# Last two batches: the third layer's mask and clip as one VectorE pass with limit tiles, and the last batch's fourth-layer operands in the ring

### Which function is being tuned?

```python
# third layer: softmax over chunks of 128 keys
scores = jnp.einsum('bhnd,bhjcd->bhnjc', q, kc) / jnp.sqrt(Dh)
scores = jnp.clip(scores, -10.0, 10.0)
scores = jnp.where(mask == 0, -10.0, scores)
attn = softmax(scores, axis=-1)
# fourth layer: softmax over all 1024 keys
scores = jnp.einsum('bhnd,bhmd->bhnm', q, k) / jnp.sqrt(HD)
scores = jnp.where(adj[None, None] == 0, -jnp.inf, scores)
attn = softmax(scores, axis=-1)
```

### What does the change do?

In batches 6 and 7 the third layer's scores have no mask matmul. A tile of limits, e^10 where there is an edge and e^-10 where there is none, is made once by ScalarE, stored, and loaded unit by unit into the buffers of `edges`; one VectorE instruction takes the maximum with e^-10 and the minimum with the limits, in place of the GpSimd clip. The operands of batch 7's fourth layer go into ring buffers, which are free after the last matmul of layers one and two, and its maxima and fourth layer have due times 100 us earlier.

```diff
+LAST_AHEAD = 100.0
+LATE = (6, 7)
+LIMITS = 4
...
-        self.maxima = b * SLOT + MAXIMA_AT
-        self.three = b * SLOT + THREE_AT
+        self.maxima = b * SLOT + MAXIMA_AT - ahead
+        self.three = b * SLOT + THREE_AT - ahead
...
+        self.in_ring = (3, B - 1)
...
+    def operands_free(layer, b):
+        if (layer, b) == seq.in_ring:
+            return [("gmm", b, 1, NT - 1), ("l1mm", b, 7)]
+        return [("sc", layer, b - 1, 2 * NT - 1, h) for h in range(4) if b]
...
-                 *(("sc", layer, b - 1, 2 * NT - 1, h) for h in range(4) if b))
+                 *operands_free(layer, b))
...
+            bound = "lim" if b in LATE else "clip"
+            if b in LATE:
+                older = seq.limit_before(b, i)
+                step(t - 8.0, ("lml", b, i), ("lmst", NT - 1), ("mul", len(seq.at) - 1, 1, NT - 1, 3),
+                     *(("lim", *older, p) for p in range(2) if older))
             for p in range(2):
-                step(t + 2.4 + p, ("clip", b, i, p), ("ex", 2, b, i, 2 * p), ("ex", 2, b, i, 2 * p + 1))
+                step(t + 2.4 + p, (bound, b, i, p), ("ex", 2, b, i, 2 * p), ("ex", 2, b, i, 2 * p + 1), when(b in LATE, "lml", b, i))
...
+        def operand(m, l, b):
+
+            if (l, b) == seq.in_ring:
+                return ring[:, 2 * m:2 * m + 2, :].rearrange("p a n -> p (a n)").bitcast(F16).rearrange("p (h n) -> p h n", h=4)
+            return (qs, ks)[m][l]
...
+                    nc.scalar.activation(pair[:, 1, :], absent[:, t, :], ACT.Exp, bias=consts[:, 4:5], scale=2.0 * CLIP)\
+                        .then_inc(s_lims, 1)
...
+                    nc.vector.scalar_tensor_tensor(tile, tile, math.exp(-CLIP), limit(b, i).unsqueeze(1).broadcast_to([P, 2, HALF]),
+                                                   ALU.max, ALU.min).then_inc(s_lim, 1)
...
-                    mm(o, ks[l][0:n_rows, h, jt * P:(jt + 1) * P], qs[l][0:n_rows, h, cols], start=True, stop=False)
-                    mm(o, identb[:, :], absent[:, jt, cols], start=False, stop=True).then_inc(s_xw, 1)
+                    masked = l == 2 and b in LATE
+                    ins = mm(o, operand(1, l, b)[0:n_rows, h, jt * P:(jt + 1) * P], operand(0, l, b)[0:n_rows, h, cols],
+                             start=True, stop=masked)
+                    if not masked:
+                        ins = mm(o, identb[:, :], absent[:, jt, cols], start=False, stop=True)
+                    ins.then_inc(s_xw, 1)
```

More of the change, by code:

```diff
@@ L56 @@
     "act": dict(pres=1.1, gev=0.92, gev1=0.5, htc=0.92, rowc=1.0, rowx=1.15, wg=0.26, rs=0.48, xtc=0.92, rho1=1.12, wg1=0.22,
-                hi=1.01, mrw=0.2, mxe=1.25, mln=0.25, u3=0.52, ex=0.49, rc=1.26, adjt=0.3, pow=2.2),
+                hi=1.01, mrw=0.2, mxe=1.25, mln=0.25, u3=0.52, ex=0.49, rc=1.26, adjt=0.3, pow=2.2, lims=1.1),
     "dve": dict(mul=1.25, hn=1.0, xadd=1.12, xadd1=1.26, stat=2.25, gam=4.34, norm=2.15, top=1.4, tau=1.28, dm=0.4,
-                vp=0.7, top1=1.3, dm1=0.25, vm1=0.65, l1=1.35, lo=1.2, vb=1.13, mxr=1.17, mrl=0.2, mto=0.1, mu=0.62, absn=0.6, abs8=0.65, eps=0.67, edm=1.2, lw=3.0),
+                vp=0.7, top1=1.3, dm1=0.25, vm1=0.65, l1=1.35, lo=1.2, vb=1.13, mxr=1.17, mrl=0.2, mto=0.1, mu=0.62, absn=0.6, abs8=0.65, eps=0.67, edm=1.2, lw=3.0, lim=1.25),
     "pool": dict(clip=1.15, ad=1.35, res=2.35),
-    "sp": dict(gx=0.5, rowd=0.5, rho=0.5, edge=0.5, adjn=0.5, absd=0.5, abl=0.5, ld=0.5, st=0.5, part=0.5, stack=1.4, mrd=1.2,
+    "sp": dict(gx=0.5, rowd=0.5, rho=0.5, edge=0.5, adjn=0.5, absd=0.5, abl=0.5, ld=0.5, st=0.5, part=0.5, stack=1.4, mrd=1.2, lmst=0.5, lml=0.5,
                eds=0.5, loads=3.0),
@@ L64 @@
 TAIL = {"pe": 0.18, "act": 0.11, "dve": 0.09, "pool": 0.05, "sp": 0.0}
-LANDING = dict(adjt=8.0, eds=3.5, loads=6.0, gx=4.0, rowd=2.5, rho=5.5, edge=4.0, adjn=4.0, absd=3.0, abl=3.0, ld=4.5, st=3.5, part=5.5, stack=3.8, mrd=2.5)
+LANDING = dict(lmst=3.5, lml=3.0, adjt=8.0, eds=3.5, loads=6.0, gx=4.0, rowd=2.5, rho=5.5, edge=4.0, adjn=4.0, absd=3.0, abl=3.0, ld=4.5, st=3.5, part=5.5, stack=3.8, mrd=2.5)
 def width(stage):
@@ L73, with __init__ @@
 class Times:
-    def __init__(self, b):
+    def __init__(self, b, last):
+        ahead = LAST_AHEAD if last else 0.0
         self.tiles = b * SLOT
@@ L103, in __init__ @@
     def __init__(self, B):
-        self.at = [Times(b) for b in range(B)]
+        self.at = [Times(b, b == B - 1) for b in range(B)]
+        self.in_ring = (3, B - 1)
         units, tiles, rows, u0, lds, xts, u3, edges, absents = [], [], [], [], {0: [], 1: [], 2: []}, [], [], [], []
@@ L131, in __init__ @@
         self.drains = [u for u in self.units if u[0] == 2]
+        self.limits = [u for u in self.drains if u[1] in LATE]
         self.drain_no = {u: k for k, u in enumerate(self.drains)}
@@ L184, in absent_before, with limit_before @@
         return self.absents[i - 2] if i >= 2 else None
+    def limit_before(self, b, i):
+        k = self.limits.index((2, b, i))
+        return self.limits[k - LIMITS][1:] if k >= LIMITS else None
     def chunk_freed_by(self, b, i):
@@ L258, in main_unit @@
             step(t + 0.6 + 0.5 * h, ("ex", layer, b, i, h), ("sc", layer, b, i, h),
-                 ("av", *seq.units[m - 2]) if m >= 2 else ("absn", NT - 1))
+                 ("av", *seq.units[m - 2]) if m >= 2 else ("absn", NT - 1), when(m == 0, "lmst", NT - 1))
         if layer == 2:
+            bound = "lim" if b in LATE else "clip"
[3 more added lines that the diff above has]
+                     *(("lim", *older, p) for p in range(2) if older))
             for p in range(2):
-                step(t + 2.4 + p, ("clip", b, i, p), ("ex", 2, b, i, 2 * p), ("ex", 2, b, i, 2 * p + 1))
-            use(t + 4.6, ("den", b, i), ("rc", 2, b, i), ("clip", b, i, 0), ("clip", b, i, 1))
+                step(t + 2.4 + p, (bound, b, i, p), ("ex", 2, b, i, 2 * p), ("ex", 2, b, i, 2 * p + 1), when(b in LATE, "lml", b, i))
+            use(t + 4.6, ("den", b, i), ("rc", 2, b, i), (bound, b, i, 0), (bound, b, i, 1))
             use(t + 5.6, ("av", 2, b, i), ("mu", 2, b, i), ("den", b, i), ("vb", 2, b))
@@ L368, in stages @@
         step(t0 + 91.7, ("mrl", b), ("mrw", b))
-        step(t0 + 92.0, ("mrd", b), ("mrl", b), *(("sc", 3, b - 1, 2 * NT - 1, h) for h in range(4) if b))
+        step(t0 + 92.0, ("mrd", b), ("mrl", b), *operands_free(3, b))
         for i in range(2 * NT):
@@ L390, in stages @@
         step(100.0 + 10.0 * it, ("pres", it), ("abs8", it))
+        step(100.0 + 8.0 * it, ("lims", it), ("abs8", it), when(it, "lmst", it - 1))
+        step(102.0 + 8.0 * it, ("lmst", it), ("lims", it))
     for i in range(4):
@@ L462, in in_turn @@
             left -= 1
-            idle_at[e] = now + WORK[e][stage[0]]
+            idle_at[e] = now + WORK[e][stage[0]] * (0.5 if stage[0] == "sc" and stage[1] == 2 and stage[2] in LATE else 1.0)
             events.append(idle_at[e])
@@ L547, in build @@
         edge_d = scratch("edge_d", [NT, P, N])
+        limit_d = scratch("limit_d", [NT, P, N])
         absent_d = scratch("absent_d", [NT, P, N], BF16)
@@ L578, in build @@
         ones = sb("ones", [P, P])
-        consts = sb("consts", [P, 4])
+        consts = sb("consts", [P, 5])
         wcat0 = sb("wcat0", [P, 2, 68])
@@ L686, in build, with limit, limit_loaded, bounded @@
         s_ed = sem("edge_made")
+        s_lims = sem("limits_made")
+        s_lmst = sem("limits_stored")
+        s_lml = [sem(f"limits_loaded{i}") for i in range(LIMITS)]
+        s_lim = sem("bounded_by_limits")
         s_set = sem("weights_ready")
         s_fin = sem("all_stored")
+        def operand(m, l, b):
+            if (l, b) == seq.in_ring:
+                return ring[:, 2 * m:2 * m + 2, :].rearrange("p a n -> p (a n)").bitcast(F16).rearrange("p (h n) -> p h n", h=4)
+            return (qs, ks)[m][l]
+        def limit(b, i):
+            k = seq.limits.index((2, b, i))
+            return edges[:, :, :].rearrange("p a n -> p (a n)")[:, k % LIMITS * HALF:(k % LIMITS + 1) * HALF]
+        def limit_loaded(b, i):
+            k = seq.limits.index((2, b, i))
+            return s_lml[k % LIMITS], 16 * (k // LIMITS + 1)
+        def bounded(b, i, p):
+            return (s_lim, nth["lim", b, i, p]) if b in LATE else (s_clip, nth["clip", b, i, p])
+        def stacked(l, b):
+            return s_stack[l], 96 * (b + 1) + (16 if (l, b) == seq.in_ring else 0)
         def slot(stage):
@@ L814, in _ @@
                     sp.dma_start(pair[:, 2 + it % 2, :].bitcast(I32), adj[it * P:(it + 1) * P, :]).then_inc(s_adjn[it % 2], 16)
+                elif name == "lmst":
+                    it, = key
+                    sp.wait_ge(s_lims, it + 1)
+                    sp.dma_start(limit_d[it, :, :], pair[:, 1, :]).then_inc(s_lmst, 16)
+                elif name == "lml":
+                    b, i = key
+                    half, jt = i // NT, i % NT
+                    sp.wait_ge(s_lmst, 16 * NT)
```

(58 more changed lines are left out.)

### Where does the old version spend its time?

The page is one execution under the profiler, slowest core; times in us unless marked ns, Lnnn a source line. Parts: engine busy times, 40 slices in busy tenths (PEclk is TensorE's granted clock), DMA queues, the critical chain, the costliest instruction groups (busy, mean ns, idle before and its releaser), DMA issues. The chain is left out here.

```text
span 2019.4 us, 30551 instructions
## 1 busy us (share of the span) xinstructions
PE 1725.2 (85%) x10360; PEld 668.7 (33%) x10360; DVE 1632.0 (81%) x2819; ACT 1169.6 (58%) x2115; POOL 544.6 (27%) x405
## 2 busy tenths in 40 slices
PE   4566779868989889998999889999989899989877
PEld 1124225323423334333433333333433343322312
DVE  7998898999999789978999799978997776265361
ACT  5011234426655666557665766557665777698685
POOL 0000234413340244204340245104340343154000
PEclk9777889989999999999999999999999999999959
DMA  8242631452254322642155313542152303210210
GB/s 306 87 148 74 187 116 63 147 171 86 68 157 150 92 60 92 183 147 69 58 157 168 86 57 104 174 137 70 47 166 97 89 16 95 74 48 17 63 52 11
DMA packets 142649, 211.43 MB, mean 105 GB/s; under 512 B 9824, under 2 KB 86112, under 8 KB 142496
## 3 DMA queue, kind: packets, MB, share of 16 engines
q1 hardware_dynamic: 141344, 205.29, 33.7%
q10 hardware_dynamic: 1152, 4.19, 0.5%
HBM read 169.22 MB, written 40.11 MB: 104 GB/s over the span
## 5 line engine op out<-in xcount | busy, mean ns | idle before, releaser
L1067 ACT ACTIVATE pair<-psX 128x512 f32<-128x512 f32 x1024 | 546.7, 600 | 249.5 <-PE psX L1525 249.0
L1162 DVE SCALAR_TENSOR_TENSOR ring<-rho,cj,edges 128x1024 f32<-128x1024 f32 x448 | 602.4, 1391 | 16.3 <-PE psX L1431 7.5
L905 POOL TENSOR_SCALAR pair<-pair 128x1024 f32<-128x1024 f32 x256 | 315.5, 1239 | 732.8 <-ACT pair L1067 732.4
L1524 PE MATMUL psX<-qs,ks 96*128 96x512 f16 (+1 forms) x1024 | 396.6, 387 | 36.1 <-ACT pair L1067 9.5
L1525 PE MATMUL psX<-absent,identb 128*128 128x512 fp8e4 x1024 | 393.5, 384 | 0.0
L1352 DVE CUSTOM_DVE_ANT_0 psX<-psX,absrow 128x1024 f32<-128x1024 f32 x256 | 309.5, 1235 | 58.4 <-PE psX L1508 58.4
L1431 PE MATMUL psX<-ring,vp 128*32 128x512 f32 x2048 | 285.4, 679 | 73.2 <-DVE ring L1162 69.9
L1043 ACT ACTIVATE psX<-psX,mcol 128x1024 f32<-128x1024 f32 x256 | 278.4, 1088 | 102.4 <-DVE mcol L1352 101.5
L1550 PE MATMUL psX<-pair,vals 128*32 128x512 f32 x2048 | 275.0, 608 | 2.4 <-ACT pair L1067 1.6
L1524 PEld LDWEIGHTS psX<-qs,ks 96*128 96x128 f16 (+1 forms) x1024 | 100.2, 98 | 394.4 <-issue 175.1
L915 POOL TENSOR_TENSOR U<-U,chunk 128x512 f32<-128x512 f32 x112 | 166.2, 1484 | 211.6 <-DVE chunk L1380 210.3
(11 more groups left out here) (143 smaller groups left out, 1578.8 us busy)
## 6 DMA issues: line engine op xcount, KB each, us to landing
edges<-edge_d SPq DMA_DIRECT2D x112, 512.0 KB, 3.4
rho<-rows_d SPq DMA_DIRECT2D x64, 512.0 KB, 4.8
absrow<-absent_d SPq DMA_DIRECT2D x64, 256.0 KB, 2.6
xb<-xs_d SPq DMA_DIRECT2D x32, 512.0 KB, 4.1
parts_d<-hilo SPq DMA_DIRECT2D x32, 512.0 KB, 3.1
xs_d<-xb SPq DMA_DIRECT2D x24, 512.0 KB, 3.2
qs<-parts_d SPq DMA_DIRECT2D x48, 256.0 KB, 4.8
ks<-parts_d SPq DMA_DIRECT2D x48, 256.0 KB, 5.9
```

The source lines that it names most:

```text
L905: nc.gpsimd.tensor_scalar(tile, tile, math.exp(CLIP), math.exp(-CLIP), ALU.min, ALU.max).then_inc(s_clip, 1)
L1067: nc.scalar.activation(pair[:, 2 * (m % 2) + h // 2, (h % 2) * HALF:(h % 2 + 1) * HALF], slot(use), ACT.Exp)\
L1162: nc.vector.scalar_tensor_tensor(g_buf(stage), rho_buf(("rho", b, h)), cj[:, b % 2, jt, h:h + 1], edge, ALU.max, ALU.mult).then_inc(s_mul, 1)
L1524: mm(o, ks[l][0:n_rows, h, jt * P:(jt + 1) * P], qs[l][0:n_rows, h, cols], start=True, stop=False)
```

### How long did it take before?

| | |
|---|---|
| median of 3 runs | 2026.35 us (2018.26 to 2029.87) |
| profiled execution | 2021.18 us, span 2019.4 us |
| TensorE busy | 1725.2 us (85%) |
| VectorE busy | 1632.0 us (81%) |
| ScalarE busy | 1169.6 us (58%) |
| GpSimd busy | 544.6 us (27%) |
| mean granted TensorE clock | 0.942 |

### What was expected?

Late in the run the limit changes by stage, with VectorE becoming the limit of both third-layer stretches. Terms of -3, +6 and -15 us were put at -12 to -15 in all, giving 2012 us, range 1988 to 2034.

### What happened to the run time?

Run time went up by 0.83%.

The changed kernel took 2041.65 us (median of 4 runs, 2040.11 to 2044.88), the kernel before beside it 2024.26 us: a ratio of 1.0083, 95% interval [1.0061, 1.0105]. It is slower by some 17 us, where about 12 us less were forecast.

The account below looks back on a forecast made before the run.

Parts of the forecast that it names:

- The case for slower: Whole kernel: both VectorE stretches pass on their overflow and the tail order delays batch 6; about 2042 us, chance 0.14.
- the VectorE overflow: Third-layer stretches of batches 6 and 7: VectorE work beyond the stretch, about 137 in 125 and 99 in 93 us.
- The tail: Batch 7's maxima start about 1890 instead of 1912, beside batch 6's fourth layer; about -15 us.
- The setup: Making and storing the limit tiles at the kernel's start; the prediction's sum had no term for it.
- Batch 6's third layer and batch 5's fourth layer behind it: 1570 to 1757 us: VectorE becomes the limit, low-priority work slides into the next stretch, TensorE has room; about -3 us.
- Batch 7's third layer: 1757 to 1850 us: VectorE and ScalarE both full and feeding one another; about +6 us.
- The rival: Third layers of batches 6 and 7: without masks TensorE idles more, its clock falls, matmuls come late; no chance given.

### Why was the prediction wrong?

**The outcome and its cause.** The kernel became slower because two new costs outweigh a gain of the forecast size. The main cost is the VectorE pass in place of GpSimd's clip: without mask matmuls and without making the limit tiles, the kernel took 2029.07 us with the bound on VectorE and 2012.36 with the clip on GpSimd, 16.7 us apart (the first also loads the limits, for which VectorE never waited in the profile). The other is the making of the limit tiles, 11 to 14 us (ratio to the kernel before 1.0066 and 1.0083 with it, in two series, and 1.0012 without); 7.5 of them went when the tiles were made later, behind weights that had been stuck behind them. The gain is that of the ring operands with the earlier due times: alone, they gave 2012.04 us against 2028.02 (ratio 0.9917 [0.9895, 0.994]), some 16 us. The removed mask matmuls were worth nothing in the total: 2029.07 without and 2030.27 with them beside the VectorE pass, 2012.36 and 2012.04 beside the clip on GpSimd. That is -16 + 17 + 11 to 14 + 0, or +12 to +15; measured were +17 and, in the second series, +13 us. These kernels lead from the one before to the changed one, a part at a time, so that the steps add up to the whole by construction: they say where the cost lies and are no second proof of its size.

The Trainium skill, "Perfetto Trace Analysis", section "Optimizing Scalar/DVE Operations", says that when VectorE is saturated, moving work to ScalarE or even GpSimd may make sense, but that between GpSimd and VectorE it might not help, as they share an SBUF read port. Here it did help: with the clip on GpSimd the kernel was 16.7 us faster, through stretches that VectorE otherwise filled to 90% (127.2 of 142 us) and 89% (95.4 of 107).

**The case for slower: right number, by luck.** The prediction named 2042 us for the case that the VectorE overflow is passed on and the tail gains nothing, and 2041.65 was measured. The overflow was passed on, but the tail gained 13.6 us; the making of the limit tiles, which that case did not contain, cost about as much.

**The tail, forecast at -15: right.** The prediction let batch 7's maxima start before batch 6's fourth layer is done, as their operands no longer wait for it. In the changed kernel they did, and the time from the last bound of batch 7's third layer to the end fell from 171.7 to 158.1 us, by 13.6. The first row maximum comes 44 us after that bound, about as forecast (42), where it came 65 us after it, and the maxima then run between batch 6's units instead of alone.

**The setup, forecast at nothing: the missing term.** The sum did not contain the making of the limit tiles at all. It is eight ScalarE passes of 1.15 us at a time when ScalarE is nearly idle (0.44 us busy between 50 and 75 us of the kernel before), which looks free. But the tiles go through one buffer: each waits for the store of the one before, and while ScalarE waited, everything behind it in its queue waited too. Weights whose input was ready at 59 us were made at 67, and VectorE, the busy engine at that time, stood still for 7.67 us. With the same passes and stores made behind the weights the kernel took 2031.91 us against 2039.42, 7.5 us less. The step that failed is a term put at nothing without a reason: 11 to 14 us for work on an engine with time to spare, which has to be priced by what stands behind it in the queue.

**Batch 6's third layer and batch 5's fourth layer behind it, forecast at -3: wrong sign, +7.4.** The prediction reckoned that VectorE's overflow would slide into the fourth-layer stretch, and that TensorE's 24.5 us saved would pay. The overflow was sized well (about 137 us of VectorE work, 44 of them the pass; the trace shows 127.6 in the stretch, with 39.6 of the pass), but it did not slide: VectorE's row maxima for batch 5 are in that queue too, and the fourth layer needs them, through the maxima rows. The last row maximum came 126.6 us after the end of batch 4's fourth layer, and not 121.6; the fourth layer of batch 5 began after 142.5 us, and not 134.9. All five profiled kernels with the pass took 194 to 197 us from the end of batch 4's fourth layer to that of batch 5's, the kernel before 187. And TensorE's saving paid nothing beside the pass, as TensorE was not the limit there: with the masks put back the third-layer stretch took the same 142 us. Where VectorE was not full it did pay in this stretch: with the clip on GpSimd and VectorE at 94.7 us, it took 126 us without the masks and 137 with them, and the two layers together 7 us less. Most of that was lost again in the stages behind (2 us left at the end of the profiled runs).

**Batch 7's third layer, forecast at +6: right in kind, half in size, +12.7.** VectorE's work rose from 56 to 95 us and ScalarE already had 86; the stretch went from 96 to 108 us (105 to 108 in the five profiled kernels with the pass). VectorE was busy 95.3 of the 108 us and ScalarE 87.6: they fed each other, as the prediction said, and neither ran full, while the price was VectorE's overflow alone. Part of the rest is the pass itself: 1218 ns in the median, but 3365 at most, beside GpSimd's sums, as the trace of the changed kernel shows in these rows. In this stretch the 32 passes took 43.5 us, where 32 times the median is 39.0.

```profile
1802.61 4.50 DVE L1465 SCALAR_TENSOR_TENSOR pair<-pair,edges 128x1024 f32<-128x1024 f32 x2
1802.72 3.31 POOL L990 TENSOR_TENSOR xb<-xb,bo 128x1024 f32<-128x1024 f32 x1 [3.44 <-DMA xb<-xs_d]
1807.26 1.93 PE L1621 MATMUL psX<-pair,ones 128*32 128x512 f32 x8 [1.50 <-DVE pair L1465]
```

Two passes that take 2.4 us alone took 4.50, GpSimd's sum 3.31 where it took 2.36 to 2.37 before, and the denominators waited for them. The Trainium skill, "SBUF — State Buffer", section "Who interferes with whom", says that a VectorE instruction with two SBUF inputs contends with a GpSimd instruction that reads SBUF, as its second input comes through the shared read interface. The trace agrees: all nine passes of the 64 that took over 1260 ns overlapped a sum on GpSimd, and together the 64 took 6.0 us more than at their median. The row maxima, of whose two inputs one is in PSUM, kept 1230 to 1240 ns in the mean in that stretch, with the pass on VectorE (first row) and with the clip on GpSimd (second).

```profile
L1429 DVE CUSTOM_DVE_ANT_0 psX<-psX,absrow 128x1024 f32<-128x1024 f32 x32 | 39.0, 1230 | 5.2 <-PE psX L1593 5.1
L1425 DVE CUSTOM_DVE_ANT_0 psX<-psX,absrow 128x1024 f32<-128x1024 f32 x32 | 39.0, 1240 | 22.3 <-PE psX L1589 22.2
```

**The clock is not the cause.** In the changed kernel the granted clock fell to 0.66 of 2.4 GHz in the mean between 1800 and 1825 us, so that it stood at its lower level of 1.2 GHz for part of that time, after TensorE had been busy 18.4 of 25 us, where the kernel before had 1.00 after 22.3 of 25. The rival, that the clock falls for want of the mask matmuls and costs the time, does not fit: beside the pass and without making the limit tiles, the masks raised it from 0.92 to 0.96 and from 0.89 to 0.93 over the two third-layer stretches, and the totals were within 1.2 us; without masks and with the clip on GpSimd it was 0.93 and 0.92, and the kernel was 16.7 us faster.

**What stays open.** Some 4 us of the setup's cost with the stall taken away, with intervals that overlap. How the 16.7 us of the VectorE pass divide was not tried by itself: the contention with GpSimd lengthened the passes by 6.0 us in all, which is no measure of what the kernel lost by it, and the pass also let the clock fall a little (0.89 against 0.92 in batch 7's stretch).

### What carries over to other kernels?

A gain on an engine counts only in the stretch where that engine is the limit: 128 matmuls of 0.38 us taken away here shortened one stretch by 11 us at best and moved nothing in the total, and 64 VectorE passes put where VectorE was busy 59 to 72% of the time cost 17 us, as they delay row maxima that the next stage waits for. Preparatory work on an idle engine was not free here, as something urgent stood behind it in that engine's queue: look at what it waits for, above all at stores through a single buffer, and put it behind the last urgent instruction. When a change has several parts, price and run them apart: the ring operands alone were 16 us faster.

### What had not been expected of the hardware

GpSimd's sum of two SBUF tensors of 128x512 took 1270 ns in the mean with the clip on GpSimd, and 1572 with the pass on VectorE, which had been meant to relieve GpSimd:

```profile
L981 POOL TENSOR_TENSOR U<-U,chunk 128x512 f32<-128x512 f32 x26 | 33.0, 1270 | 47.6 <-DVE chunk L1453 46.7 <-ACT pair L1140 1.0
```

```profile
L983 POOL TENSOR_TENSOR U<-U,chunk 128x512 f32<-128x512 f32 x27 | 42.4, 1572 | 258.4 <-DVE chunk L1457 258.4
```

The first row is of the kernel with no mask and the clip on GpSimd, the second of the changed kernel, both from the start of batch 6's third layer to the end of batch 7's (count, busy us, mean ns, idle us). The median is 1276 ns in the changed kernel as it was before (both 27 sums): ten of its sums took 1703 to 2196 ns, and each of these overlapped a VectorE instruction with two SBUF inputs, eight of them the new pass; in the kernel before one did, with 1702 ns. The Trainium skill, "GPSIMD Engine Reference", section "4.1 Engine selection", puts elementwise work on VectorE, and one-input work on GpSimd at about line rate. For the one-input clip the trace agrees as far as it goes: it took 1040 ns in the median on GpSimd, less than the 1218 ns of the two-input bound on VectorE; the clip itself was not run on VectorE.
